# Two attention layers and a gated image scan: residual by image columns, whole-column gate products, results copied on VectorE

**Profiler page.** How to read it: one execution, slowest core, us unless ns; L and a number is a source line. 1 busy time by engine, 2 the same in 40 slices (tenths; PEclk the granted TensorE clock), 3 DMA queues, 4 the chain that set the end, 5 groups by cost and what they waited for, 6 DMA issues and landing times.

```text
span 355.7 us, 15764 instructions
## 1 busy us (share of the span) xinstructions
PE 322.4 (91%) x6970; PEld 208.1 (59%) x6970; DVE 261.9 (74%) x439; ACT 236.2 (66%) x445; POOL 131.5 (37%) x118
## 2 busy tenths in 40 slices
PE   4947889999999999999999999999976999996994
PEld 3733436766767676767667677677544344432563
DVE  0863258978978888788889898888567499998262
ACT  2336457667766685776677677767528699896393
POOL 2004254664456446544654664564124000000000
PEclk9986699999999999999999999999998799998999
DMA  8500000000000000000000000000000000000023
GB/s 223 193 0 2 0 5 5 4 4 4 4 5 5 4 5 4 6 2 6 5 4 5 4 4 4 6 4 4 4 3 2 0 1 0 0 2 0 29 89 118
DMA packets 9106, 6.77 MB, mean 19 GB/s; under 512 B 464, under 2 KB 8784, under 8 KB 9040
## 3 DMA queue, kind: packets, MB, share of 16 engines
q1 hardware_dynamic: 8768, 5.65, 5.2%
q10 hardware_dynamic: 272, 0.13, 0.1%
HBM read 3.68 MB, written 2.10 MB: 16 GB/s over the span
## 4 chain that ended last, share of the span: by engine, by line
PE 74%; DVE 13%; ACT 7%; issue 4%; DMA 1%; POOL 0%; SPq 0%; DVEq 0%
PE st_both L756 16%; DVE rden L595 9%; PE num_den L835 6%; PE bank L856 5%; PE num_den L846 5%; PE bank L866 5%; PE bank L936 4%; PE st_both L769 4%; PE bank L821 3%; PE bank L814 3%; PE s_both L708 3%; PE st_both L925 3%; PE s_both L740 2%; PE s_both L880 2%; PE s_both L944 2%
## 5 line engine op out<-in xcount | busy, mean ns | idle before, releaser
L300 POOL TENSOR_TENSOR arena<-kT,mat 128x512 bf16<-128x512 f32 x64 | 65.3, 1041 | 112.8 <-ACT kT L369 112.8
L350 ACT ACTIVATE arena<-st_both 128x1024 f32<-128x1024 f32 x64 | 65.6, 1024 | 60.5 <-PE st_both L769 60.1
L588 DVE TENSOR_REDUCE neg_max<-s_both 128x16 bf16<-128x1024 f32 x64 | 78.4, 1224 | 30.4 <-PE s_both L740 29.8
L756 PE MATMUL st_both<-arena,kT 32*64 32x256 f32 x1024 | 73.0, 395 | 3.1 <-ACT arena L350 2.5
L595 DVE RECIPROCAL rden<-num_den 128x128 f32<-128x128 f32 x64 | 60.8, 953 | 16.0 <-PE num_den L846 14.8
L304 POOL TENSOR_TENSOR arena<-qT,mat 128x1024 f32<-128x1024 f32 x32 | 60.6, 1894 | 0.0
L835 PE MATMUL num_den<-arena 128*32 128x64 f32 x2048 | 41.8, 221 | 3.6 <-issue 1.3
L756 PEld LDWEIGHTS st_both<-arena,kT 32*64 32x64 f32 x1024 | 33.0, 132 | 14.1 <-ACT arena L350 3.6
L846 PE MATMUL num_den<-arena,mat 128*32 128x128 f32 x1024 | 40.5, 276 | 0.2
L835 PEld LDWEIGHTS num_den<-arena 128*32 128x32 f32 x2048 | 34.4, 110 | 8.1 <-DVE rden L595 6.3
L369 ACT ACTIVATE kT<-bank,vec 64x256 f32<-64x256 f32 x64 | 30.1, 470 | 4.4 <-PE bank L857 2.8
(11 more groups left out here) (119 smaller groups left out, 500.2 us busy)
## 6 DMA issues: line engine op xcount, KB each, us to landing
gate<-x SPq DMA_DIRECT2D x8, 256.0 KB, 4.9
out<-o_sb SPq DMA_DIRECT2D x7, 256.0 KB, 2.3
mat<-mats SPq DMA_DIRECT2D x1, 739.0 KB, 6.0
th_raw<-bmats SPq DMA_DIRECT2D x1, 672.0 KB, 6.7
mat<-mats SPq DMA_DIRECT2D x1, 128.0 KB, 2.2
out<-o_sb SPq DMA_DIRECT2D x1, 128.0 KB, 1.9
out<-o_sb ACTq DMA_DIRECT2D x1, 128.0 KB, 2.3
vec<-vecs SPq DMA_DIRECT2D x1, 5.0 KB, 5.5
```

The costliest lines, as they stand in the source:

```text
L300: nc.gpsimd.tensor_tensor(kbd_v[l][:, :, half], by_head(kT[l])[:, :, half], head_only[:, :, half], ALU.mult).then_inc(k_bd[l], 1)
L350: act.activation(P_row[:, v], st_both[:], ACT.Exp).then_inc(exp_done[l], 1)
L588: nc.vector.tensor_reduce(neg_max[:, :, v * 2 * QH:(v + 1) * 2 * QH], s_both[:].rearrange("p s (c k) -> p s c k", k=WTOK), AX.X, ALU.max, ...
L756: mm(st_win[rows_of[i // 2], i % 2, par], kT[l][quad[i], at_w], qbd_v[l][quad[i], :, at_w], start=par == 0, stop=False)
```

**Old kernel.**

| view | reading |
|---|---|
| three timed runs | 355.04, 356.57, 358.34 us |
| profiled execution | 358.53 us, span 355.7 us, mean granted clock 0.966 |
| busy share, PE, DVE, ACT, POOL | 91%, 74%, 66%, 37% |
| stage 0 to 22 us (transposes in) | starts on the first x load at 5.06 us |
| stage 276 to 353 us (columns) | PE 27.95, DVE 26.35, ACT 25.84 us busy of 28 in 282 to 310 us |
| same stage, 310 to 324 us | PE 10.99, DVE 12.87, ACT 13.94 us busy of 14 |
| same stage, 338 to 356 us | PE 12.86, DVE 7.51, ACT 10.67 us busy of 18 |
| a gate product, in the chain of waits at 289.85 us | 0.86 us (two records) |
| residual copies (L436), in the chain of waits, 309 to 324 us | 0.61, 0.61 and 1.22 us (two) |

**Computes.**

```python
# x: (32, 16, 16, 64): 32 images of 16x16 tokens, 64 channels, f32
def _gn(v, G=32, eps=1e-05): ...            # group norm over H, W and pairs of channels

def _L0_conv_ref(x, w_qkv, b_qkv, w_o, b_o):      # two window attentions, 8x8 windows, 8 heads
    y = _mhsa(_window_partition(x), w_qkv, b_qkv, w_o, b_o, None)
    ys = jnp.roll(_window_reverse(y), shift=(-SH, -SW), axis=(1, 2))
    ys = _mhsa(_window_partition(ys), w_qkv, b_qkv, w_o, b_o, mask)
    return jnp.roll(_window_reverse(ys), shift=(SH, SW), axis=(1, 2))

def _L1_conv_ref(x, Wi, bi, Wl, bl, Wg, bg, Wo, bo, gamma, beta, lower_bound):
    inp = jax.nn.silu(x @ Wi + bi)
    gate = jax.nn.silu(x @ Wg + bg)
    lam = jax.nn.sigmoid(x @ Wl + bl)             # lower_bound is 0
    inp = (1.0 - lam) * inp
    hiddens = _bidir(inp, lam, 0) + _bidir(inp, lam, 1)   # h = lam * h + inp, both ways
    mu = jnp.mean(hiddens, axis=-1, keepdims=True)        # axis 0: images, axis 1: rows
    var = jnp.mean(jnp.square(hiddens - mu), axis=-1, keepdims=True)
    feat = (hiddens - mu) * jax.lax.rsqrt(var + 1e-05) * gamma + beta
    return feat * gate @ Wo + bo

x = x + _L0_conv_ref(_gn(x), ...)
x = x + _L1_conv_ref(_gn(x), ...)
```

**Modification.** x2 and xn2 hold the columns outermost ("k b r" in place of "b k r"), so each column is 512 elements in a row; `gates` and `project` read it as it lies, and the copy `x2_cols` with its bias goes. The bias of the output is added, from a row that comes with the constants, when the result is copied, now on VectorE behind `gated` of two columns later. out_ps moves from bank 2 to bank 4, and the centring of column 6 from bank 4 to bank 2, so that it waits for gate reads and no longer for `normed`; it is issued ahead of the second variance. Products that nobody reads are issued ahead of the first transposes (four) and ahead of the last part of the second norm (two); those behind that norm were there.

```diff
-        gate_ps, hc_ps = [b[:] for b in bank[0:4]], [bank[i][:] for i in (4, 5, 6, 7, 0, 1, 4, 5)]
-        out_ps, var_ps = gate_ps[2], gate_ps[3]
+        gate_ps, hc_ps = [b[:] for b in bank[0:4]], [bank[i][:] for i in (4, 5, 6, 7, 0, 1, 2, 5)]
+        out_ps, var_ps = hc_ps[0], gate_ps[3]
...
-        x2_v = x2[:].rearrange("p (g i e r) -> p g i r e", g=2, i=PAIRS, r=SIDE)
+        x2_v = x2[:].rearrange("p (e g i r) -> p g i r e", g=2, i=PAIRS, r=SIDE)
+        x2_img = x2[:].rearrange("p (k b r) -> p b k r", b=IMAGES, r=SIDE)
+        xn2_img = xn2.rearrange("p (k b r) -> p b k r", b=IMAGES, r=SIDE)
...
             def residual(step, slot):
                 act.wait_ge(xt_done, step + 1)
-                act.activation(x2_img.rearrange("p (g i) t -> p g i t", g=2)[:, :, bass.ds(step * 2, 2), :],
-                               bank[slot][:].rearrange("p (g i t) -> p g i t", g=2, i=2), ACT.Copy).then_inc(res_in, 1)
+                to = x2[:].rearrange("p (k g j) -> p g k j", k=COLS, g=2)[:, :, :, step * 2 * SIDE:(step + 1) * 2 * SIDE]
+                for g in range(2):
+                    act.activation(to[:, g], bank[slot][:, g * TOK:(g + 1) * TOK].rearrange("p (k j) -> p k j", k=COLS),
+                                   ACT.Copy).then_inc(res_in, 1)
...
-            def residual_by_col(k):
-                act.activation(by_image(x2_cols[:, k * CTOK:(k + 1) * CTOK]), x2_by_col[:, :, k], ACT.Identity,
-                               bias=V["bout"]).then_inc(x2_cols_done, 1)
...
-            def results(k):
-                act.wait_ge(out_done, k + 1)
-                wait(act, stored[k % 2], DMA_INC * (k // 2))
-                act.activation(o_sb[k % 2][:], out_ps, ACT.Copy).then_inc(o_done, 1)
...
+            def results(k):
+                dve.wait_ge(out_done, k + 1)
+                wait(dve, stored[k % 2], DMA_INC * (k // 2))
+                nc.vector.tensor_tensor(o_sb[k % 2][:].rearrange("p (j c) -> p j c", j=BLOCKS),
+                                        out_ps.rearrange("p (j c) -> p j c", j=BLOCKS),
+                                        M["bout_rows"][:, None, :].broadcast_to([128, BLOCKS, 128]),
+                                        ALU.add).then_inc(o_done, 1)
...
             for k in range(1, COLS):
                 gated(k)
+                if k >= 2:
+                    results(k - 2)
+            results(COLS - 2)
+            results(COLS - 1)
...
             pe.wait_ge(perms_in, DMA_INC)
+            for _ in range(2 * WARM_UP):
+                mm(bank[7][:, 0:TOK], M["ident"], mat[:, 0:TOK], start=True, stop=True)
...
+            warm_up(bank[6][:, 0:TOK])
             second_norm(bank[0], LAST, 17)
             warm_up(bank[6][:, 0:TOK])
...
-                    mm(by_image(gate_ps[n % 4]), M[w], xn2_by_col[:, :, k], start=True, stop=True).then_inc(lig_done, 1)
+                    mm(gate_ps[n % 4], M[w], xn2_col(k), start=True, stop=True).then_inc(lig_done, 1)
 
             def centred(k):
-                if 4 <= k < 6:
+                if 4 <= k < 7:
                     wait(pe, lig_sb, 3 * COLS - 8 + k + 1)
-                elif k >= 6:
-                    wait(pe, normed_done, k - 5)
+                elif k == 7:
+                    wait(pe, normed_done, 2)
...
-                wait(pe, x2_cols_done, k + 1)
...
-                    mm(out_ps[:, cs], x2_cols[:, at], M["ident"], start=True, stop=False, is_transpose=True)
+                    mm(out_ps[:, cs], x2[:, at], M["ident"], start=True, stop=False, is_transpose=True)
...
             variance(0)
+            centred(6)
             variance(1)
-            centred(6)
             variance(2)
```

More of the change, by code:

```diff
@@ L52 @@
         ("wg", 128), ("wout", 128), ("head_rows", QH), ("den_cols", 2 * 32), ("of_pair", 2),
-        ("group_half", 64), ("group_both", 128), ("center", 128), ("mean", 128))
+        ("group_half", 64), ("group_both", 128), ("center", 128), ("mean", 128), ("bout_rows", 128))
 BMATS = (("ident_b", WTOK), ("shift_rows", NWIN * WTOK), ("region", NWIN * WTOK), ("other_region", NWIN * WTOK),
@@ L106, in conv_preact_kernel @@
         SCANS = 2 * IMAGES * LEN_R + 2 * SIDE * LEN_B
-        ARENA = SLOTS * SCANS + 2 * IMAGES * HALF_TOK
+        ARENA = SLOTS * SCANS + IMAGES * HALF_TOK
         FIRST = slice(0, PAIRS - 1)
@@ L127, in conv_preact_kernel @@
         fwd_b, bwd_b = ([part(SIDE * LEN_B) for _ in range(SLOTS)] for _ in range(2))
-        x2_cols = part(IMAGES * HALF_TOK)
         xn = {l: sb(f"xn{l}", [128, TOK]) for l in LAYERS}
@@ L178, in conv_preact_kernel @@
         stat2_done = sem("stat2_done")
-        biased, xn2_done, xn2_act, xn2_pool, x2_cols_done = (
-            sem(n) for n in ("biased", "xn2_done", "xn2_act", "xn2_pool", "x2_cols_done"))
+        biased, xn2_done, xn2_act, xn2_pool = (sem(n) for n in ("biased", "xn2_done", "xn2_act", "xn2_pool"))
         lig_done, lig_sb, lamr_sb, lamb_sb, inp_done, inpb_sb, scan_done = (
@@ L191, in conv_preact_kernel @@
         out_rows = out.rearrange("(j b) h (w t) c -> (b h) j w (t c)", j=BLOCKS, t=2)
-        x2_v = x2[:].rearrange("p (g i e r) -> p g i r e", g=2, i=PAIRS, r=SIDE)
-        x2_by_col = x2[:].rearrange("p (b k r) -> p b k r", k=COLS, r=SIDE)
-        x2_img = x2[:].rearrange("p (b t) -> p b t", t=HALF_TOK)
+        x2_v = x2[:].rearrange("p (e g i r) -> p g i r e", g=2, i=PAIRS, r=SIDE)
+        x2_img = x2[:].rearrange("p (k b r) -> p b k r", b=IMAGES, r=SIDE)
+        xn2_img = xn2.rearrange("p (k b r) -> p b k r", b=IMAGES, r=SIDE)
         x_win_v = x_win.rearrange("p (n t) -> p n t", t=TOK)
@@ L310, in _ @@
             for b in xn2_pool_images:
-                cs = slice(b * HALF_TOK, (b + 1) * HALF_TOK)
-                nc.gpsimd.tensor_scalar(xn2[:, cs], x2[:, cs], rstd2[:, b:b + 1], shift2[:, b:b + 1],
+                nc.gpsimd.tensor_scalar(xn2_img[:, b], x2_img[:, b], rstd2[:, b:b + 1], shift2[:, b:b + 1],
                                         ALU.mult, ALU.add).then_inc(xn2_pool, 1)
@@ L406, in _ @@
             for b in xn2_act_images:
-                cs = slice(b * HALF_TOK, (b + 1) * HALF_TOK)
-                act.activation(xn2[:, cs], x2[:, cs], ACT.Identity, bias=shift2[:, b:b + 1],
+                act.activation(xn2_img[:, b], x2_img[:, b], ACT.Identity, bias=shift2[:, b:b + 1],
                                scale=rstd2[:, b:b + 1]).then_inc(xn2_act, 1)
@@ L447, in _ @@
             gates_in(1)
-            act.wait_ge(y_out[2], PAIRS * 4)
             for k in range(2, COLS):
@@ L451, in _ @@
                 inputs_by_row(k - 1)
-                residual_by_col(k - 2)
             act.preload_act_table_set("natural_log_exp_and_others")
@@ L475, in _ @@
             squares(1)
-            for k in range(COLS - 2, COLS):
-                residual_by_col(k)
-            for t in range(1, COLS + 3):
+            for t in range(1, COLS + 1):
                 if 1 <= t <= COLS:
@@ L484, in _ @@
                     reciprocals(t - 1)
-                if t >= 3:
-                    results(t - 3)
             act.wait_ge(o_done, COLS)
@@ L506, in windows_in @@
                                       bank[2 + slot][:].rearrange("p (i t) -> p i t", i=2)).then_inc(win_in, 1)
-                dve.wait_ge(res_in, step + 1)
+                dve.wait_ge(res_in, 2 * step + 2)
                 for g in range(2):
@@ L510, in windows_in @@
                         b = step * 2 + i + g * PAIRS
-                        last = nc.vector.bn_stats(stats[:, bass.ds(b, 1), :], x2_img[:, bass.ds(b, 1), :])
+                        last = nc.vector.bn_stats(stats[:, b], x2_img[:, b])
                 last.then_inc(stat_done, 1)
@@ L550, in xn2_images @@
                 for b in images:
-                    cs = slice(b * HALF_TOK, (b + 1) * HALF_TOK)
-                    nc.vector.tensor_scalar(xn2[:, cs], x2[:, cs], rstd2[:, b:b + 1], shift2[:, b:b + 1],
+                    nc.vector.tensor_scalar(xn2_img[:, b], x2_img[:, b], rstd2[:, b:b + 1], shift2[:, b:b + 1],
                                             ALU.mult, ALU.add).then_inc(xn2_done, 1)
@@ L578, in add_residual @@
                 for g in range(2):
-                    nc.vector.bn_stats(stats[:, bass.ds(n + g * PAIRS, 1), :],
-                                       x2_img[:, bass.ds(n + g * PAIRS, 1), :]).then_inc(stat2_done, 1)
+                    nc.vector.bn_stats(stats[:, n + g * PAIRS], x2_img[:, n + g * PAIRS]).then_inc(stat2_done, 1)
             by_half_unit = lambda t: t[:].rearrange("p (v q) -> p v q", v=2)
@@ L694, in _ @@
                 if step >= 2:
-                    pe.wait_ge(res_in, step - 1)
+                    pe.wait_ge(res_in, 2 * step - 2)
                     pe.wait_ge(win_in, step - 1)
@@ L699, in _ @@
                         image = g * PAIRS + step * 2 + i
-                        at_i = (g * 2 + i) * HALF_TOK
-                        o = bank[slot][:, at_i:at_i + HALF_TOK].rearrange("p (c r) -> p r c", r=SIDE)
```

(5 more changed lines are left out.)

**Outcome.** Run time stayed within half a per cent, down by 0.48%.

The changed kernel took 356.76 us (median of 20 runs, 354.13 to 360.06), the kernel before 357.96 us beside it (20 runs): a ratio of 0.9952, 95% interval 0.9929 to 0.9974, so 1.7 us less, by the interval 0.9 to 2.5. The profiled execution took 356.85 us with a span of 354.7 us. TensorE is busy 91% of the span as before, ScalarE 64% (66%), VectorE 75% (74%).

The account below looks back on a forecast made before the run. The change acts at three places, the tail's loop setting most of the sum: 4.8 us lost, minus 4 to 5.8, minus 0.5, so +0.3 to -1.5 us. Predicted 355.6 us, range 351.5 to 360.0.

Parts of the forecast that it names:

- The tail's loop: After column 3's variance: copies behind VectorE's normalisation make about 6.4 us per two columns; tail 22 us against 17.2, 4.8 more.
- the pace of the gates and centrings: Gate and centring products: TensorE's own pace, without gaps; whole columns change none of their columns.
- Column 3's variance: Before the tail: comes about 4 us earlier than at 335.78, or 5.8 us with the early gates.
- The last four residual copies on ScalarE: Of eight residual copies ScalarE loses, the last four lie in the chain of waits, 2.4 us.
- The early gates: Switch from attention to scans: an unread product starts gates about 1.8 us earlier if the clock stays up; little over even odds.
- The gain at the start: Input transposes: unread products ahead of them save about half a microsecond, since the transposes run at half speed.
- The risk: Tail: gaps near 2 us drop TensorE's clock, variances and projections double, some 5 us more, 361 us; slower by over 1%: 0.17.

**Why the prediction was right, and what it mis-sized.**

The forecast was 355.6 us from 356.57, a change of -0.3%, within 1% either way; measured was -0.48%. The main cause of so small a change: in the traces, everything up to the variance product of column 3 gained about 6 us, and the tail behind it lost 5.3 us, 5.0 of them through the new place of the copies in VectorE's queue.

- **The tail's loop was right.** The forecast said that the copy of a column, issued behind the normalisation of the column two later, ties variance, logarithm, square, exponential, two VectorE passes, copy and projection into a loop of 6.4 us for two columns (its terms as listed add to 6.3), and lengthens the tail by 4.8 us. The trace shows 6.50 us for two columns, and a tail (column 3's variance to the end of the last copy) of 22.45 us where it was 17.18: 5.27 more. Most of the half microsecond that was missing lies behind the two loops: 9.45 us, for which the forecast gave about 9 without terms. That this is the cause is shown by two runs. With the copies back on ScalarE, and the output's bias left out, the tail took 17.78 us and the kernel 0.980 of before. With the copies left on VectorE, and only the order of copy and normalisation exchanged, it took 17.46 us and the kernel 0.984 of before, against 0.995 for the change as made: 5.0 us in the tail of the traces, 1.1% or some 4 us by the times. The Trainium skill says that the queues of ScalarE, VectorE and GpSimd are strictly first in, first out (Perfetto Trace Analysis, Tensor Engine Instruction (MATMUL, LD_WEIGHTS)). The trace agrees: the copy of column 1 starts at 333.81 us, right behind the second normalising pass, some 2 us after its projection ended.
- **TensorE set the pace of the gates and centrings, as forecast.** From the first to the fifth centring all eight traces take 26.60 or 26.61 us, with and without ScalarE's residual copies, with gate products read in runs of 16 elements and written by images, or read and written whole.
- **Column 3's variance came forward by what was forecast, but the parts were mis-sized.** The stretch from the fifth centring to that variance fell by 3.75 us (about 4 forecast). The last four residual copies on ScalarE were booked at the 2.4 us that the chain of waits gave them. With the eight residual copies put back on ScalarE, that variance came 1.19 us later in the trace, and the time did not show it (0.9951 of before, as against 0.9952). The seventh centring in its old bank and place costs 1.33 us, and the kernel then took 0.999 of before. About 1.2 us remain. In the kernel before, which has both old parts, TensorE idled 2.17 us and then ran a variance in 1.75 us and a centring in 4.68, where 1.1 and 3.60 are usual: 1.7 us lost, at a granted clock of 0.62 from 324.0 and 0.54 from 325.6 to 328.0 us. The kernel before with the unread products added shows the same (1.79 and 4.64 us), and neither part brought it back alone. That the remainder is this clock is likely, but no run parts it from the rest.

TensorE's timeline of the kernel before in that stretch, the variance of column 1 and the seventh centring:

```profile
324.09 1.75 PE L944 MATMUL s_both<-th_raw,mat 128*128 128x512 f32 x2 [2.17 <-ACT th_raw L463]
325.63 4.68 PE L936 MATMUL bank<-arena,mat 128*128 128x512 f32 x8
```

- **The early gates came, and that was in part luck.** The forecast gave 1.8 us, at odds a little better than even, if the unread products (their results are never used) ahead of the last norm kept TensorE's clock up. In the changed kernel the stretch from first gate to first centring fell from 9.97 to 8.19 us, 1.78 us. Of the six traces that have these products, four have 8.2 us and two have 9.6 to 9.7, with a granted clock of 0.53 to 0.62 over the first gates; the two without have 9.97 and 10.58. Six executions fit such odds and cannot fix them.
- **The gain at the start was mis-sized for this trace.** Half a microsecond was forecast for the products ahead of the transposes; the changed kernel's trace shows 1.04 us (20.35 to 19.31), and five other traces with these products end the transposes between 19.35 and 20.46. The products themselves hold the first transposes back by 1.4 us (6.47 against 5.06), and the first two steps then take 2.5 us less.
- **Some errors cancelled.** The start gained 0.5 us more than forecast, the tail lost 0.5 more, and the attention, of which the forecast says nothing, took 0.5 us longer in this one trace. With the early gates the forecast's sum was 1.5 us less; the stretches of the two traces add to 1.0 less, the timed runs to 1.7. That the sum came out is no evidence for each term.
- **The risk was real but small.** The forecast's way to a slower kernel was TensorE losing its clock in the gaps of the tail, for 5 us. In one of the four traces that have the long tail the granted clock fell to 0.50 for about 3 us, and the tail took 1.7 us more.

What stays open: the kernel before with only the unread products added took 0.990 of its time, more than the change as a whole gave and more than the 2.3 us that its one trace accounts for, while taking the same products out of the changed kernel left it at 0.997, with an interval from 0.993 to 1.002, which does not part it from the changed kernel's 0.995. By the times their worth lies between nothing and about 1% of the kernel; only single executions were traced.

**What to carry to other kernels.**

Where one bank is emptied by an in-order engine, put the copy ahead of any work on that engine that waits for a later round: here exchanging two lines of the queue was worth 5 us in the tail. Freeing an engine is worth only what lies between two waits on the bounding engine, so price it from the stretch and not from its share of the chain: eight copies of 0.7 us were worth 1.2 us in a trace, which the times did not show. When a change has a gain and a loss of the same size, a net of half a per cent hides both, and times by stage marks show them.

**What the runs showed of the hardware.**

- TensorE does not come up to full speed at the same place in every execution. With the same four unread products ahead of it, the first step of transposes (from its start to that of the next step) took 1.56 us in the changed kernel's trace and 2.64 us in that of the kernel whose copies go ahead of the normalisation, then 1.61 us a step in both. The two programs are the same up to the tail. The Trainium skill says the same of the slow products at a kernel's start, that their number varies from run to run (TensorE: Matmul & The Clock Gate, What's actually happening), and these traces agree. The profile's windows print a granted clock of 1.00 in both stretches, so the half speed is read from the lengths alone; that it is the clock is inferred.
- The clock fell even in the busy attention: in the changed kernel's last pair the score products took 1.98 us, at a granted clock of 0.50, where the kernel before has 1.09, at 1.00. The attention, whose program differs little, took 248.44 to 252.39 us over the eight traces, at a mean granted clock of 0.96 to 0.98. The clock does not account for this spread alone: the longest has 0.97, and 0.96 goes with 250.74 and 250.78. The spread is more than the whole change moved, so the difference of two profiled spans (1.0 us) proves nothing here; the 20 runs a side do.

```profile
260.68 1.09 PE L751 MATMUL st_both<-arena,kT 32*64 32x256 f32 x16
263.11 1.98 PE L751 MATMUL st_both<-arena,kT 32*64 32x256 f32 x16 [0.40 <-ACT arena L349]
```

Two groups of score products of the changed kernel's last attention pair on TensorE's timeline, 2.4 us apart, at full and at half speed.
